# Fewer PE waits in the expert block loop, and the residual added by an identity product

### Which function is being tuned?

```python
def attention(query, kv, ...):
    q = query @ Wq + bq
    k, v = jnp.split(kv @ Wkv + bkv, 2, axis=-1)           # 16 heads of 16
    rel = jnp.abs(jnp.arange(Nk)[None, :] - jnp.arange(Nq)[:, None] - (Nk - Nq))
    scores = jnp.einsum('bhqd,bhkd->bhqk', q, k) * scale - slopes[:, None, None] * rel
    out = jnp.einsum('bhqk,bhkd->bhqd', jax.nn.softmax(scores, axis=-1), v)
    return out.reshape(B, Nq, E) @ Wo + bo

def experts(x, ...):
    gate_scores = jax.nn.softmax(x @ Wg + bg, axis=-1)
    topk_scores, topk_idx = jax.lax.top_k(gate_scores, 2)   # then normalised to combine_w
    for e in range(8):
        h = gelu(x @ W1[e] + b1[e])
        y = h @ W2[e] + b2[e]
        output = output + y * combine_w[..., e:e + 1]
    return output

x = x + attention(layernorm(x), ctx_1024, ...)
x = x + experts(layernorm(x), ...)
```

### Which lines change?

The output product's accumulation now starts with the identity times x, ScalarE copies the sum from PSUM over x, and VectorE only takes the statistics. In the block loop PE no longer waits for `h_done`, waits for a block's input once instead of twice, and waits for `yb_d` ahead of the odd half's `up` instead of ahead of `down`, save in the last three halves. The next block's expert number is lowered into its register in the middle of the odd half.

```diff
 # ScalarE
@@ def turn(i):
                     exps(mt, 3)
                     exps(mt, 4)
+                if b1 is not None:
+                    residual_out(b1)
                 if f1 is not None:
                     normed1(f1)
@@
+            def residual_out(t):
+                act.wait_ge(s.pr_ps, t + 1)
+                nc.scalar.copy(xr[:, t % 8, :], misc[:, D:2 * D]).then_inc(s.x2_d, 1)
@@ for k in range(2 * NBLK):
                 gelu_half(k, e)
+                if k == 2:
+                    residual_out(NT - 1)
                 if k == 4:
                     second_turned(NT - 1)
 # VectorE
             def residual(t):
-                dve.wait_ge(s.pr_ps, t + 1)
-                dve.tensor_tensor(xr[:, t % 8, :], misc[:, D:2 * D], xr[:, t % 8, :], ALU.add).then_inc(s.x2_d, 1)
                 dve.wait_ge(s.x2_d, t + 1)
+                wait(dve, s.mv2_d, t)
                 dve.bn_stats(st2[:], xr[:, t % 8, :]).then_inc(s.st2_d, 1)
@@
-                if k == 1:
+                if k == 2:
                     residual(NT - 1)
                     aggregated(NT - 1)
 # TensorE
@@ def output_product(t):
+
+                mm(misc[:, D:2 * D], ident, xr[:, t % 8, :], True, False)
                 for c in range(DC):
-                    mm(misc[:, D:2 * D], oT[:, c * P:(c + 1) * P], wos[:, c, :], c == 0, False)
+                    mm(misc[:, D:2 * D], oT[:, c * P:(c + 1) * P], wos[:, c, :], False, False)
                 mm(misc[:, D:2 * D], c16[0:2, H_SMALL:H_SMALL + P], bo_hl[:], False, True).then_inc(s.pr_ps, 1)
@@ def up(k, f, w1e):
                 t, m, par = k // 2, k % 2, k // 2 % 2
-                if f == 0:
+
+                if f == 0 and m == 0:
                     pe.wait_ge(S[f"xt_in{t % 4}"], 32 * (t // 4 + 1))
-                    wait(pe, s.h_done, k - 3)
+                if f == 0 and m == 1 and k >= 3:
+                    wait(pe, s.yb_d, 2 * ((k - 3) // 2 - 1))
@@ def down(k, f, w2e):
-                if c == 0:
+                if c == 0 and k + 3 >= 2 * NBLK:
                     wait(pe, s.yb_d, 2 * (t - 1))
                 if f == 0:
                     pe.wait_ge(s.hh_lo, k + 1)
@@ for f in range(4):
                     if here:
                         down(k - 3, f, w2e)
+
+                    if f == 1 and k % 2 and k // 2 + 1 in range(1, len(e)):
+                        pe.lower_val(e[k // 2 + 1])
                 drained(k)
```

### Where does the old version spend its time?

One profiled execution on the slowest core, in us unless ns is written; L12 is line 12 of the kernel. 1 busy time (PEld: TensorE's weight loads), 2 busy tenths in 40 slices (PEclk: granted clock), 3 DMA queues, 4 the chain that ended last, 5 costly groups with the idle time before them and its releaser, 6 DMA issues.

```text
span 449.7 us, 15384 instructions
## 1 busy us (share of the span) xinstructions
PE 407.0 (91%) x4882; PEld 308.9 (69%) x4882; DVE 317.0 (71%) x872; ACT 221.3 (49%) x587; POOL 201.2 (45%) x337
## 2 busy tenths in 40 slices
PE   5968898888899999889999999999999999999970
PEld 3756666666667877777777777776777777777750
DVE  6577888888898876753788778665666666666660
ACT  2437676776777745545474333444333444444420
POOL 3201477777787855565465333232222222223231
PEclk9999998999999999999999999999999999999996
DMA  7569586767776653165233643435332333333210
GB/s 269 120 164 278 170 269 206 202 206 218 199 213 206 192 155 112 60 154 155 61 50 69 135 63 49 48 47 33 47 43 38 43 43 44 43 50 45 26 15 0
DMA packets 75218, 51.02 MB, mean 113 GB/s; under 512 B 50560, under 2 KB 69120, under 8 KB 75008
## 3 DMA queue, kind: packets, MB, share of 16 engines
q1 hardware_dynamic: 67944, 41.57, 36.0%
q0 software_dynamic: 7152, 8.47, 11.1%
q10 hardware_dynamic: 48, 0.01, 0.0%
HBM read 28.59 MB, written 17.50 MB: 102 GB/s over the span
## 4 chain that ended last, share of the span: by engine, by line
PE 63%; DVE 11%; DMA 10%; issue 6%; POOL 3%; SPq 3%; ACT 2%; ACTq 0%; DVEq 0%; POOLq 0%
PE ps L1191 60%; DMA area<-in_x 4%; DMA out<-stage,row_id 3%; DVE mx L900 3%; DVE wts L885 2%; DMA md<-nbT 2%; PE ps L1320 1%; PE ps L1326 1%; POOL rs L544 1%; DVE st L820 1%; POOL rs L548 1%; DVE xn L830 1%; DMA area<-qd 1%; ACT wts L655 1%; ACT area L791 1%
## 5 line engine op out<-in xcount | busy, mean ns | idle before, releaser
L1191 PEld LDWEIGHTS ps<-stage,wts 128*128 x1872 | 131.9, 98 | 48.7 <-issue 11.2
L1191 PE MATMUL ps<-stage,wts 128*128 128x128 f16 x1872 | 160.4, 220 | 0.7 <-issue 0.7
L1191 PE MATMUL ps<-wts,area 128*128 x624 | 151.4, 327 | 0.4 <-DVE area L1118 0.2
L791 ACT ACTIVATE area<-ps,late 128x128 f32<-128x128 f32 x312 | 89.0, 369 | 127.2 <-PE ps L1191 112.0
L620 POOL DMA_INDIRECT out<-stage,row_id x39 | 64.3, 1648 | 145.3 <-DVE stage L1143 114.7
L1116 DVE TENSOR_SCALAR area<-area 128x512 f16<-128x512 f32 x78 | 33.4, 429 | 67.2 <-ACT area L791 65.8
L1191 PE MATMUL ps<-area 128*128 128x128 f16 (+3 forms) x832 | 66.7, 234 | 3.8 <-DMA area<-qd 1.4
L661 ACT ACTIVATE area<-ps 128x512 f32<-128x512 f32 x80 | 47.3, 599 | 27.7 <-PE ps L1191 26.7
L1191 PEld LDWEIGHTS ps<-area 128*128 128x128 f16 (+1 forms) x832 | 50.2, 102 | 13.7 <-issue 3.9
L1118 DVE SCALAR_TENSOR_TENSOR area<-area 128x512 f16<-128x512 f32 x78 | 55.2, 707 | 2.7
L900 DVE TENSOR_REDUCE mx<-ps 128x3 f32<-128x462 f32 (+1 forms) x96 | 53.0, 574 | 3.1 <-PE ps L1191 2.9
(11 more groups left out here) (132 smaller groups left out, 403.2 us busy)
## 6 DMA issues: line engine op xcount, KB each, us to landing
stage<-in_w SPq DMA_DIRECT2D x32, 512.0 KB, 4.1
area<-qd SPq DMA_DIRECT2D x16, 256.0 KB, 3.6
qd<-wts SPq DMA_DIRECT2D x48, 64.0 KB, 3.2
area<-in_x SPq DMA_DIRECT2D x16, 128.0 KB, 4.5
out<-area SPq DMA_DIRECT2D x16, 128.0 KB
xlist<-pad_rows SPq DMA_DIRECT2D x15, 130.0 KB
area<-in_b SPq DMA_DIRECT2D x1, 1024.0 KB, 5.5
area<-in_kink SPq DMA_DIRECT2D x1, 944.0 KB
```

The source lines that it names most:

```text
L791: last = nc.scalar.activation(h32[par][:, c * P:(c + 1) * P], h_ps[par][m][:, f * P:(f + 1) * P], ACT.Gelu_apprx_tanh, bias=b1T[:, ds(e[t] ...
L1191: return nc.tensor.matmul(out_, lhsT, rhs, start=start, stop=stop, skip_group_check=skip)
```

### What were the times without the change?

| | before |
|---|---|
| median of 3 runs | 451.69 us (450.24 to 454.47) |
| the profiled execution: its time, its span | 451.51 us, 449.7 us |
| PE busy | 407.0 us (91%) |
| PEld busy (weight loads) | 308.9 us (69%) |
| DVE busy | 317.0 us (71%) |
| ACT busy | 221.3 us (49%) |
| POOL busy | 201.2 us (45%) |
| busy in 150 to 180 us: PE, DVE, ACT | 27.73, 22.90, 16.84 of 30 us |
| busy in 320 to 360 us: PE, DVE, ACT | 39.98, 25.77, 15.66 of 40 us |
| granted PE clock, whole span | 0.983 |

### What happened to the run time?

Run time went down by 1.5%.

| | before | after |
|---|---|---|
| median of 9 runs each, side by side | 452.7 us | 445.5 us (444.41 to 448.54) |
| ratio, 95% interval | | 0.9845 (0.9816 to 0.9875) |
| span of the profiled execution | 449.7 us | 442.6 us |
| granted PE clock, whole span | 0.983 | 0.980 |
| first gelu starts, last gelu ends | 211.51, 432.97 us | 213.80, 425.22 us |

The account below looks back on a forecast made before the run. The prediction took PE to bound the block loop, and VectorE, or PE in the last third, the attention turns. It summed 451.7 - 8 + 4 = 447.7, say 448 us, range 442.5 to 455.

Parts of the forecast that it names:

- the likeliest case: Whole kernel: a time within 1% of before, chance 0.46, against 0.38 for faster and 0.16 for slower by over 1%.
- The loop's term, 8 us less: Block loop: keeping 4 of 7 waits and moving the register work saves 0.2 us per block, 8 us over 39 blocks.
- The lowering of the register: Block loop: computing the next expert's register mid-half instead of at its edge, counted within the 0.2 us saved per block.
- A wait remains at each edge, so the loss will not vanish.: Block loop's half boundaries: of about 0.4 us lost per block, only 0.2 us goes, since each edge keeps a wait.
- The strongest case for the other side: Edges keep the whole bubble, loop gains 1 us, 16 turns lengthen by 0.5 us: 459 us; slower by over 1%: 0.16.
- The attention's term, 4 us more: Attention, 16 turns: VectorE-limited ones stay level or lose 0.1 us, PE-limited ones (last third) lose up to 0.55 us.
- The tail: The scatter-adds at the kernel's end: no change in their time.

### Why was the prediction right in its range and wrong in the size of its terms?

The prediction said 448 us, from 8 us less in the block loop and 4 us more in the attention turns, and held a change within 1% for the likeliest case. The kernel went from 452.7 to 445.5 us (ratio 0.9845, 0.9816 to 0.9875), inside the range of 442.5 to 455 but 1.55% faster. Both terms missed, and both misses made the kernel faster than forecast: the loop gave 10.0 us where 8 were counted, and the residual's move cost 2.1 us where 4 were counted. It was the width of the range that held the result.

**The main cause.** The gain is the removal of three semaphore-wait instructions per block from PE's stream, in a loop where PE is busy for 159.1 of 160 us. Where the program has two waits at one place, one of them becomes an instruction of its own (EventSemaphore); a wait that stands alone rides on an instruction that is there anyway. With the wait for `h_done` put back beside another wait, the loop grew from 211.4 to 217.7 us and the kernel took 453.1 us, the time of before. With the same wait two steps further on, by itself, the loop took 211.5 us. With `yb_d` put back beside `hh_lo`, the loop took 215.0 us. The two differences, 6.3 and 3.5 us, make 9.8 of the 10.0 us that the loop lost (221.46 to 211.42 us). Counted by the instructions that the compiled programs have more than the changed kernel's (73 and 36), that is 0.087 and 0.098 us for each. Over the whole change it is 10.0 us for 110 instructions, 0.091 us.

No engine made PE wait there. In the trace of the kernel before, the values for `h_done` had been reached some 7 us before PE came to the wait, and those for `yb_d` some 3 us before, save one. It is the instruction stream that is full: between 240 and 400 us an EventSemaphore starts 0.106 us before the next record of the stream that is no weight load (median), although it is itself only 0.051 us long, and the address instructions start 0.124 us apart (median; 0.125 at the upper quartile). Each step has five of these, which makes 0.62 of its 0.67 us by my estimate from those figures, so little is left to hide another instruction in. Why such an instruction holds the stream for 0.106 us stays open.

The Trainium skill, "Perfetto Trace Analysis", section "Identifying Dependency Chains", says that instructions that wait on several engines may have EventSemaphore instructions inserted ahead of them; the compiled programs here agree, 260 on PE before and 150 after. The Trainium skill, "Advanced Engine Details and Errata", section "Network/Comms", gives 50 to 100 ns for reading a semaphore's value from the sequencer. The 87 to 98 ns measured here for each such instruction lie in that range; whether it is this reading that takes the time, no run here shows.

**The loop's term, 8 us less.** The place was right: PE bound, and a step of 0.92 us at the edge of a block against 0.67 us elsewhere. The size was 2 us short and its reasoning failed at one step, that the lost time is shared evenly over seven waits of which three go. The waits are not alike: three of the seven were instructions of their own and cost 0.09 to 0.10 us each, and the four that ride on others cost nothing that shows. The changed kernel has 5.49 us per block against 5.76, so 0.27 us and not 0.2.

**The lowering of the register.** The prediction counted it with the gain. Without it the loop took 211.56 us against 211.42: it gives at most 0.14 us. The shift and the mask cost PE 0.1 to 0.17 us wherever they stand: in the changed kernel the step of 0.83 us lies in the middle of the odd half, without the early lowering a step of 0.77 us lies at the edge.

**"A wait remains at each edge, so the loss will not vanish."** Half right. About 0.17 us per block is left, but it is not at the edge and not a wait. At both edges, where a wait still stands, the step is now the ordinary 0.67 us. What is left fits the shift and the mask, each of which starts 0.097 us before the stream's next record. The strongest case for the other side, that every edge keeps its whole bubble because it keeps a wait, fell with that.

**The attention's term, 4 us more.** The direction was right and the size was twice too large: the move alone made the kernel 2.1 us slower (ratio 1.0046, 1.0013 to 1.0080). The starts of ScalarE's copy into `oT`, one for each turn, show where; the last five turns before the change:

```profile
152.23 0.38 ACT L725 COPY oT<-ps 128x256 f32<-128x256 f32 x1
163.25 0.37 ACT L725 COPY oT<-ps 128x256 f32<-128x256 f32 x1 [0.15 <-PE ps L1339]
176.06 0.37 ACT L725 COPY oT<-ps 128x256 f32<-128x256 f32 x1 [0.15 <-PE ps L1339]
187.80 0.37 ACT L725 COPY oT<-ps 128x256 f32<-128x256 f32 x1
198.59 0.37 ACT L725 COPY oT<-ps 128x256 f32<-128x256 f32 x1
211.26 0.35 ACT L725 COPY oT<-ps 128x256 f32<-128x256 f32 x1
```

and after it:

```profile
152.58 0.38 ACT L727 COPY oT<-ps 128x256 f32<-128x256 f32 x1
163.85 0.37 ACT L727 COPY oT<-ps 128x256 f32<-128x256 f32 x1 [0.15 <-PE ps L1346]
176.90 0.37 ACT L727 COPY oT<-ps 128x256 f32<-128x256 f32 x1 [0.15 <-PE ps L1346]
189.53 0.38 ACT L727 COPY oT<-ps 128x256 f32<-128x256 f32 x1
200.43 0.37 ACT L727 COPY oT<-ps 128x256 f32<-128x256 f32 x1
213.55 0.35 ACT L727 COPY oT<-ps 128x256 f32<-128x256 f32 x1
```

These five turns took 59.03 us before and 60.97 after, 1.9 us more; with the residual's move alone they took 60.99. In these three profiles the granted clock was 1.00 from 150 to 210 us. In the others it was 0.94 to 0.97 there, and with the block loop's part alone, whose turns are those of before, the five took 60.4 us, so only the three can be compared. The nine turns from the second to the tenth, which the prediction took to be limited by VectorE, took 96.6 us with the block loop's part of the change alone and 96.9 with the whole change: level, as was said of them. There VectorE has its add no more, but waits for ScalarE's copy instead:

```profile
124.74 0.43 DVE L939 BATCH_NORM_STATS2 st<-area 128x6 f32<-128x256 f32 x1 [0.30 <-ACT area L731]
```

This starts 4.28 us after the turn's copy into `oT`; before the change it was 4.35 us. So only a third of the turns paid, 0.4 us each on average (0.1 to 0.9), where the prediction had up to 0.55 us for each of these and up to 0.1 us for each of the others. In the chain of waits of the changed kernel the late turns run through the new handoff, the copy, the statistics and the reciprocal root, to the transposes on PE:

```profile
194.64 0.38 ACT area L731
195.04 0.44 DVE st L939
...
196.05 0.57 POOL rs L555
196.64 0.42 DVE xn L838
197.11 0.44 PE ps L1327 x2
```

Whether these turns pay for the handoff or for the product itself was not separated. The product made PE's output stage longer by 0.43 us (from the first product to the bias row 1.50 us against 1.07), not the 0.55 us that was assumed.

**The tail.** It was said not to change. From the end of the last gelu to the end of the span it took 16.7 us before and 17.4 after, where one of the last scatter-adds took 5.05 us. Over the profiles of all the kernels it varied from 16.7 to 17.9 us, and the longest was that of the residual's move alone, so one profile of each does not show that the change made it longer.

### What carries over to other kernels?

In a loop where one engine is busy nearly all the time, count its separate wait instructions, not its waits: put each wait where no other stands and an instruction can carry it, or let one that comes later imply an earlier one. Look for a step that repeats longer than its neighbours with no releaser named; then read the engine's compiled instructions at that spot, since such time shows as "issue" or not at all. Moving scalar arithmetic in the same stream moves its cost, it does not hide it.

### What did the runs show of the hardware that was not expected?

- A wait instruction of its own on PE cost 0.09 to 0.10 us although its semaphore had been set some 7 us (`h_done`) or 3 us (`yb_d`) before; a wait carried by an address instruction cost nothing that can be seen (0.06 us for all 74 of them).
- A shift and a mask on PE's register once per block cost 0.1 to 0.17 us (a step of 0.77 or 0.83 us against 0.67). In the traces each of the two starts 0.097 us before the stream's next record (median), which is 0.19 us for both. The five address instructions that each step has beside them start 0.124 us apart, with the matmuls between them, and fit in its 0.67 us.
- PE's granted clock fell for short stretches at different places in the profiles of nearly the same attention phase. From the first copy into `oT` to the second took 10.3 and 10.8 us in the two kernels whose mean granted clock was 1.00 (2.4 GHz) from 40 to 75 us, 11.0 us in the kernel before, where it was 0.97, and 12.4 to 13.3 us in the five where it was 0.95, means over both levels, 2.4 and 1.2 GHz. In those 35 us PE was busy for 31.0 us in the kernel with the residual's move alone, and for 32.0 us in the one with the wait for `yb_d` put back beside `hh_lo`, whose clock stayed at 1.00. That is why the loop's length, and not the kernel's time, tells the small effects apart: in the loop, from 210 to 400 us, the clock was 1.00 in every kernel.
